# Output products of an attention block in tiles of 128 tokens that cross batch borders, with weights read at a stride of 64 bytes

**Trace summary.** The page is one execution under the profiler, slowest core; times in us unless marked ns, Lnnn a source line. Parts: engine busy times, 40 slices in busy tenths (PEclk is TensorE's granted clock), DMA queues, the critical chain, the costliest instruction groups (busy, mean ns, idle before and its releaser), DMA issues.

```text
span 1740.4 us, 27411 instructions
## 1 busy us (share of the span) xinstructions
PE 1585.3 (91%) x8677; PEld 1233.2 (71%) x8677; DVE 987.4 (57%) x2253; ACT 757.5 (44%) x1895; POOL 679.3 (39%) x556
## 2 busy tenths in 40 slices
PE   6899999899999999999999999999999867777776
PEld 5677777788888888888888788888888743333332
DVE  3556564566666666666666666666666542323322
ACT  2333333655555555555555555555555311111111
POOL 1000000655555555554554555454555212222322
PEclk8999999999999999999999999999999968888888
DMA  7644453214221111121112111211211059988885
GB/s 245 208 162 157 160 171 135 65 46 145 73 62 47 57 59 53 46 61 57 52 46 72 46 51 56 59 48 56 59 50 47 29 173 292 304 285 284 290 290 128
DMA packets 78703, 205.58 MB, mean 118 GB/s; under 512 B 8491, under 2 KB 34373, under 8 KB 71429
## 3 DMA queue, kind: packets, MB, share of 16 engines
q1 hardware_dynamic: 68702, 184.92, 32.6%
q0 software_dynamic: 7264, 18.09, 4.5%
q10 hardware_dynamic: 2630, 1.43, 0.3%
HBM read 150.52 MB, written 53.90 MB: 117 GB/s over the span
## 4 chain that ended last, share of the span: by engine, by line
PE 47%; DMA 16%; DVE 15%; issue 11%; ACT 9%; POOL 1%; DVEq 0%; ACTq 0%; POOLq 0%; SPq 0%
PE bank L1285 36%; DMA out_rows<-ysum,si 13%; ACT prob L779 5%; DVE probTl L914 5%; DVE negmax L904 3%; PE bank L1238 3%; ACT ctxTh L791 2%; DMA f_q<-in_wquery 2%; DVE ctxTl L920 2%; PE bank L1153 1%; DMA xg<-n_rows,gi 1%; PE bank L1384 1%; PE bank L1277 1%; DVE mask L981 1%; ACT qpTh L808 1%
## 5 line engine op out<-in xcount | busy, mean ns | idle before, releaser
L779 ACT ACTIVATE prob<-bank,negmax 128x375 f32<-128x375 f32 x448 | 255.8, 574 | 418.2 <-DVE negmax L904 418.2
L699 POOL TENSOR_TENSOR prob<-prob,rinv 128x1500 f32<-128x1500 f32 x112 | 301.0, 2687 | 258.5 <-DVE rinv L909 258.5
L704 POOL TENSOR_TENSOR qpTl<-qpf,qpTh 128x512 fp32r<-128x512 f32 x112 | 144.3, 1288 | 255.2 <-ACT qpTh L808 255.2
L904 DVE TENSOR_REDUCE negmax<-bank 128x1 f32<-128x375 f32 x448 | 226.8, 539 | 27.6 <-PE bank L1285 19.8
L914 DVE TENSOR_TENSOR probTl<-bank,probTh 125x512 fp32r<-125x512 f32 x336 | 211.1, 684 | 16.3 <-ACT probTh L786 16.0
L920 DVE TENSOR_TENSOR ctxTl<-bank,ctxTh 128x512 fp32r<-128x512 f32 (+1 forms) x128 | 78.5, 624 | 239.0 <-ACT ctxTh L791 239.0
L1285 PE MATMUL bank<-w_oh,ctxTh 128*112 128x512 f32 x512 | 203.2, 397 | 2.9 <-DVE x L939 1.5
L1285 PE MATMUL bank<-w_ol,ctxTh 128*112 128x512 f32 x512 | 202.1, 395 | 0.0
L1285 PE MATMUL bank<-w_oh,ctxTl 128*112 128x512 f32 x512 | 202.0, 395 | 0.0
L786 ACT CAST probTh<-bank 125x512 fp32r<-125x512 f32 x336 | 173.7, 594 | 1.3 <-PE bank L1238 1.3
L1285 PE MATMUL bank<-probTh,kvh 125*128 125x512 f32 (+1 forms) x384 | 148.8, 387 | 26.6 <-DVE kvTl L930 26.6
(11 more groups left out here) (144 smaller groups left out, 2932.3 us busy)
## 6 DMA issues: line engine op xcount, KB each, us to landing
w13s<-in_w SPq DMA_DIRECT2D x32, 1536.0 KB, 7.7
qp_rows<-qst SPq DMA_DIRECT2D x32, 896.0 KB, 4.2
qpf<-qp_rows SPq DMA_DIRECT2D x96, 256.0 KB, 2.7
w2s<-in_w SPq DMA_DIRECT2D x32, 768.0 KB, 10.4
f_q<-in_wquery SPq DMA_DIRECT2D x16, 544.0 KB, 4.1
n_rows<-n2w SPq DMA_DIRECT2D x32, 252.0 KB, 2.4
xs<-in_x SPq DMA_DIRECT2D x32, 224.0 KB, 4.3
x<-in_x SPq DMA_DIRECT2D x32, 224.0 KB, 2.6
```

Of the source, the lines that this page charges most:

```text
L699: nc.gpsimd.tensor_tensor(prob[n % 2][:, :, :], prob[n % 2][:, :, :], rinv[:, n % 2, :].rearrange("s (h l) -> s h l", l=1).broadcast_to([P ...
L704: nc.gpsimd.tensor_tensor(qpTl[n % 2][:, :], qpf[n % 2][:, :], qpTh[n % 2][:, :].bitcast(F32), ALU.subtract).then_inc(q_split, 1)
L779: nc.scalar.activation(prob[n % 2][:, j, :], banks[bank][:, 0:L], ACT.Exp, bias=negmax[:, n % 2, j:j + 1], accum_out=rsum[:, n % 2, j:j + ...
L904: nc.vector.tensor_reduce(negmax[:, n % 2, j:j + 1], banks[bank][:, 0:L], AX.X, ALU.max, negate=True).then_inc(max_done, 1)
```

**Timings so far.**

| what | before |
|---|---|
| median of 3 runs | 1740.47 us (1740.34 to 1740.68) |
| the profiled execution | 1742.28 us, its span 1740.4 us |
| busy: PE, PEld | 1585.3 us (91%), 1233.2 us (71%) |
| busy: DVE, ACT, POOL | 987.4 us (57%), 757.5 us (44%), 679.3 us (39%) |
| output products (three forms, x512 each) | 203.2 + 202.1 + 202.0 us, means 397, 395, 395 ns |
| their weight loads with `ctxTl` | mean 175 ns |
| chain that ended last: PE, DMA, DVE, issue, ACT | 47%, 16%, 15%, 11%, 9% |

**Task.**

```python
def attention(hidden_q, kv_c, Wq, w_kc_q, w_kc_kv, W_qr, W_kr, Wo):      # 16 heads
    q_hk = (hidden_q @ Wq.T).reshape(b, s, H, K)
    q_big = einsum('bshk,hkq->bshq', q_hk, w_kc_q)
    kv_rope = kv_c * cos[None] + rotate_half(kv_c) * sin[None]
    q_r = einsum('bshq,hqr->bhsr', q_big, W_qr)
    k_r = einsum('bld,hdr->bhlr', kv_rope, W_kr)
    attn = softmax(einsum('bhsr,bhlr->bhsl', q_r, k_r))
    ctx_c = einsum('bhsl,bld->bhsd', attn, kv_rope)
    ctx_lat = einsum('bhsd,hkd->bshk', ctx_c, w_kc_kv)
    return ctx_lat.reshape(b, s, H * K) @ Wo.T

x = x + attention(layernorm(x), ctx, ...)
x = x + experts(layernorm(x), ...)      # tokens run through in the order (s, b); 64 places per expert
```

**Modification.** Blocks of 128 tokens run over the batch borders: 28 blocks of four units, each unit 32 tokens x 16 heads. The query tile is put into (token, head) order as it is split, so the context comes out in that order, and the weights of head h are every sixteenth element of `ctxTh`. Residual, normalisation and router act on 128 rows. The count per batch is cut out of the masks of one or two blocks by a product with a shifted identity (`moves`). The loop is written out in full, a whole batch of queries is loaded at once, and one pair of experts is loaded early instead of two.

```diff
-GB = 4
-NG = B // GB
-NU = GB * H * S // UC
+UT = UC // H
+NU = B * S // UT
+TB = B * S // P
+UB = P // UT
...
+def pieces(n):
+
+    b, q = divmod(UT * n, S)
+    if q + UT <= S:
+        return [(b, 0, q, UT)]
+    return [(b, 0, q, S - q), (b + 1, S - q, 0, UT - S + q)]
...
+def loop_steps():
...
+    for t in range(NU + 9):
...
+        summed, normed, routed, ended = (block_at(lag) for lag in (9, 10, 11, 12))
+        k, quarter = divmod(t - 6, UB)
...
+                if ended is not None:
+                    s += [("count", b) for b in range(B) if (S * b + S - 1) // P == ended]
...
+            if 0 <= k < TB:
+                s.append(("out", (k, quarter * BLK + j)))
...
-        ctxTh = sm("ctxTh", [P, H * S], F32R)
-        ctxTl = sm("ctxTl", [P, H * S], F32R)
+        ctxTh0, ctxTl0 = sm("ctxTh0", [P, P, H], F32R), sm("ctxTl0", [P, P, H], F32R)
...
-        EARLY = 2
+        EARLY = 1
...
+        def by_token(t, at, w):
+
+            return t[:, :, at:at + w].rearrange("p h q -> p q h")
+
+        def ctx_place(t, n):
+
+            return t[n // UB % 2][:, n % UB * UT:(n % UB + 1) * UT, :]
...
-            region_steps("head", 0, body_steps(True, False))
-            with eng.Fori(1, NG - 1) as g:
-                region_steps("body", g, body_steps(False, False))
-            region_steps("last", NG - 1, body_steps(False, True))
+            region_steps("loop", 0, loop_steps())
...
+            def load_tile(b):
+                sp.dma_start(qpf[b % 2][:, :, :], qp_rows[b].rearrange("p (h s) -> p h s", h=H)).then_inc(qp_in[b % 2], 16)
...
 # GpSimd, the lower part of the queries
-                    nc.gpsimd.tensor_tensor(qpTl[n % 2][:, :], qpf[n % 2][:, :], qpTh[n % 2][:, :].bitcast(F32), ALU.subtract
-                                            ).then_inc(q_split, 1)
+                    for b, at, q, w in pieces(n):
+                        c = slice(at * H, (at + w) * H)
+                        last = nc.gpsimd.tensor_tensor(qpTl[n % 2][:, c].rearrange("p (q h) -> p q h", h=H),
+                                                       by_token(qpf[b % 2], q, w),
+                                                       qpTh[n % 2][:, c].bitcast(F32).rearrange("p (q h) -> p q h", h=H),
+                                                       ALU.subtract)
+                    last.then_inc(q_split, 1)
...
 # ScalarE, the upper part of the queries and of the context
-                    for _, at, c, w in halves(n):
-                        last = nc.scalar.copy(ctxTh[:, c:c + w], banks[bank][:, at:at + w])
-                    last.then_inc(ctx_upper, 1)
+                    nc.scalar.copy(ctx_place(ctxTh, n), banks[bank][:, :].rearrange("p (q h) -> p q h", h=H)
+                                   ).then_inc(ctx_upper, 1)
...
-                    nc.scalar.copy(qpTh[n % 2][:, :], qpf[n % 2][:, :]).then_inc(q_upper, 1)
+                    for b, at, q, w in pieces(n):
+                        act.wait_ge(qp_in[b % 2], (b // 2 + 1) * 16)
+                        last = nc.scalar.copy(qpTh[n % 2][:, at * H:(at + w) * H].rearrange("p (q h) -> p q h", h=H),
+                                              by_token(qpf[b % 2], q, w))
+                    last.then_inc(q_upper, 1)
...
 # TensorE, the output products and the counts
-                    c = slice(h * S, (h + 1) * S)
-                    last = split(banks[OUT][0:S, :], [(ctxTh[:, c], ctxTl[:, c], w_oh[:, h, :], w_ol[:, h, :])],
-                                 h == 0, h == H - 1)
+                    last = split(banks[OUT][:, :], [(ctxTh[k % 2][:, :, h], ctxTl[k % 2][:, :, h], w_oh[:, h, :],
+                                                     w_ol[:, h, :])], h == 0, h == H - 1)
                     if h == H - 1:
                         last.then_inc(ready[OUT], 1)
+                elif kind == "count":
+                    k, o = divmod(S * n, P)
...
+                    both = o + S > P
+                    last = nc.tensor.matmul(banks[bank][0:S, 0:E], moves[:, P + o:P + o + S], mask[k % 2][:, :],
+                                            start=True, stop=not both)
+                    if both:
+                        last = nc.tensor.matmul(banks[bank][0:S, 0:E], moves[:, o:o + S], mask[(k + 1) % 2][:, :],
+                                                start=False, stop=True)
+                    last.then_inc(ready[bank], 1)
```

More of the change, by code:

```diff
@@ L47, with first_unit, last_unit, block_at @@
 AHEAD = ("kvtr", "kvsplit", "qsplit")
-BELOW = 39500
+BELOW = 43200
 NS, NT, T0, ACC, OUT = 3, 3, 3, 6, 7
[L53 to L77, removed]
-    s = []
[L81 to L97, removed]
+def pieces(n):
[3 more added lines that the diff above has]
+    return [(b, 0, q, S - q), (b + 1, S - q, 0, UT - S + q)]
+def first_unit(b):
+    return b * S // UT
+def last_unit(b):
+    return ((b + 1) * S - 1) // UT
+def loop_steps():
+    s = []
+    for t in range(NU + 9):
+        def block_at(lag):
+            k, r = divmod(t - lag, UB)
+            return k if r == 0 and 0 <= k < TB else None
+        keys = [i for i in range(1, B) if first_unit(i) - 2 == t]
+        summed, normed, routed, ended = (block_at(lag) for lag in (9, 10, 11, 12))
+        k, quarter = divmod(t - 6, UB)
+        s += [("rope", i) for i in keys]
         for j in range(BLK):
@@ L100, in body_steps @@
                 s += [("scores", (t, j)), ("exp", (t, j))]
-            if j == 1 and (t + 1 < NU or not last):
+            if j == 0:
+                if routed is not None:
+                    s.append(("logits", routed))
+                if ended is not None:
+                    s += [("count", b) for b in range(B) if (S * b + S - 1) // P == ended]
+            if j == 1 and t + 1 < NU:
                 s.append(("qsplit", t + 1))
-            s += [("out", (t - 3, *heads[k])) for k in range(j * len(heads) // BLK, (j + 1) * len(heads) // BLK)]
             if j == 2 and normed is not None:
                 s.append(("ln2b", normed))
-            if j == 1 and routed is not None:
-                s.append(("logits", routed))
-            if j == 2 and has(t - 2):
+            if 0 <= k < TB:
+                s.append(("out", (k, quarter * BLK + j)))
+            if j == 2 and 0 <= t - 2 < NU:
                 s.append(("ctx", t - 2))
+            if j == 2 and routed is not None:
+                s.append(("route", routed))
             if j == 3 and t < NU:
                 s += [("rinv", t), ("norm", t)]
-        if routed is not None:
-            s.append(("route", routed))
         if summed is not None:
             s.append(("ln2a", summed))
-        for c in range(LB):
-            if has(t - 1):
-                s.append(("tr", (t - 1, c)))
+        if 0 <= t - 1 < NU:
+            s += [("tr", (t - 1, c)) for c in range(LB)]
         if normed is not None:
             s.append(("n2tr", normed))
-        if keys_at(2) is not None:
-            s += [("kvtr", keys_at(2)), ("kvsplit", keys_at(2))]
+        s += [(kind, i) for i in keys for kind in ("kvtr", "kvsplit")]
     return s
@@ L181, in put @@
             count[bank] += 1
-        loop = name in ("head", "body", "last")
+        loop = name == "loop"
         def s_bank():
@@ L195, in region @@
                 put((kind, *n), s_bank())
-            elif kind in ("fa", "fo", "logits"):
+            elif kind in ("fa", "fo", "logits", "count"):
                 put((kind, n, 0), s_bank())
@@ L210, in region @@
                 put((kind, n, 0), ACC)
-            elif kind == "out" and n[2] == 0:
-                put((kind, n[1], 0), OUT)
+            elif kind == "out" and n[1] == 0:
+                put((kind, n[0], 0), OUT)
             elif kind == "bank":
@@ L245, in attention_then_experts @@
     plan.region("plast", project_steps(False, True), 1)
-    plan.region("head", body_steps(True, False), 1)
-    plan.region("body", body_steps(False, False), NG - 2)
-    plan.region("last", body_steps(False, True), 1)
+    plan.region("loop", loop_steps(), 1)
     NQR = 4
@@ L254, in attention_then_experts @@
                 + [("bank", (1 + E // NPL, OUT))], 1)
-    outs_before = plan.before("head", 0, OUT)
+    outs_before = plan.before("loop", 0, OUT)
     UP, HTR, GTR, DOWN = 0, 2, 4, 6
@@ L306, in attention_then_experts @@
         kvTh1, kvTl1 = am("kvTh1", [P, LE], F32R), am("kvTl1", [P, LE], F32R)
[L307 to L310, removed]
+        qpf = [am(f"qpf{i}", [P, H, S]) for i in range(2)]
+        n2w = am("n2w", [P, ROW])
         negmax = am("negmax", [P, 2, BLK])
@@ L317, in attention_then_experts @@
         rs1 = am("rs1", [S, 2])
[L318 to L328, removed]
+        st2 = am("st2", [P, 6])
+        mv2 = am("mv2", [P, 2, 2])
+        ve2 = am("ve2", [P, 1])
+        rs2 = am("rs2", [P, 2])
+        negm = am("negm", [P, 1])
+        e8 = am("e8", [P, 8])
+        se = am("se", [P, 1])
+        rse = am("rse", [P, 1])
+        mask = [am(f"mask{i}", [P, E], BF16) for i in range(2)]
```

(134 more changed lines are left out.)

107 lines of the change are left out of this document (36 added, 71 removed).

**Estimate beforehand.** TensorE was taken to set the attention loop's pace, busy 193.06 of 200 us. From 1740.5 us, minus 44 for output products, plus 6 for the expert pair and 1 for the tail, came 1704 us, range 1692 to 1750.

**Outcome.** The kernel now needs 5.0% more time.

The changed kernel takes 1827.2 us (median of 4, 1822.7 to 1830.6) beside 1740.4 us: a ratio of 1.050, with a 95% interval of 1.047 to 1.054. It is 5% slower. The profiled execution has a span of 1822.9 us.

What follows compares the result with a forecast made beforehand.

Steps and rivals of the forecast that it cites:

- The step that failed: Attention loop: TensorE, busy 193.06 of 200 us, sets the pace; DVE, ACT and POOL have room for query copies and batch counts.
- four rounds of normalisation and router less: Attention loop: four rounds of normalisation and router fall away, taken to pay for the new count products; no net time.
- The saving of output products: Attention loop: 1344 output matmuls instead of 1536, starting 0.23 us apart; 192 x 0.23 = 44 us less.
- That the strided load lasts at most 0.17 us: Output products' weight loads, one element per 64 bytes: at most 0.17 us, under the 0.23 us slot, so expected hidden.
- a row of 12 transpositions: Trace before: 12 transpositions, each loading 125 packed columns, take 1.47 us; so a packed load fits in about 0.12 us.
- The way to end slower that the prediction named: Output products: fp32 strided loads of 0.30 us outlast their slots; 94 us return, about 1798 us; chance of slower overall 0.25.
- The expert pair that is loaded later: Final stage, DMA 85% busy: one pair less loaded early, 2.36 MB at 265 GB/s, up to 8.9 us, taken as 6.
- The longer start and drain: End of the loop: the last block's 48 output products drain alone, but are moved work; 1 us for the longer tail.

**Why the prediction was wrong.**

The prediction was 1704 us, faster, by 44 us less work of output products. The kernel took 1827 us, 5% more.

**The main cause of the loss is where the count and router products stand in the step.** The count, which is new on TensorE, took one of the three score banks at the beginning of the step, behind the transpositions and the first scores, where DVE and so the exponentials lag; TensorE then waited 2.0 to 2.7 us per block of 128 tokens for an exponential, 49.1 us in 900. The router's products, which in the kernel before stood behind the second output product of the step, now came before ScalarE had copied their input, 22.6 us of waits in 900. With both moved to later places in the step and the count to another bank, and strided loads and casts kept, the kernel took 1732.9 us instead of 1827.2, which takes back all of the loss and leaves it 0.4% faster than before (95% interval 0.2 to 0.7%). Moving the count alone to the end of the step gave 1774.5 us, and 1761.8 when it stayed in a score bank; the router was not moved alone. A group is 128 query rows, 448 of them in the loop: TensorE's idle time per group went from 0.074 us before to 0.242 after; times 448 these are 75 of the 80 us by which the loop grew.

**The step that failed** was "a TensorE slot saved is time saved, and the softmax engines have room for the less regular copies of the query tiles and for the batch counts". It was read off busy shares, 133, 111 and 105 us of 200, and these did not become full. What counted was the order on each engine: DVE does the routing and three transpositions' lower parts before the next maximum, which in the step read from the trace began 3.6 us after the scores it belongs to, and a new product that takes a bank at that point hands this delay to TensorE. The count products were put at nothing, as paid for by four rounds of normalisation and router less. Each is a row of some 0.2 us, but where they stood they caused a wait of 2.0 to 2.7 us per block.

**The saving of output products** was predicted as 44 us, 0.098 us per group, and none of it was seen: 0.815 us per group before and after. With count and router moved, without the long waits, it was 0.057, so 25 us. Two things took the rest. A strided load is not hidden everywhere: the first of a triple is loaded behind a matmul of 376 columns, and the slot of that first product is 0.28 us, not 0.23; with count and router moved and the weights read from neighbouring elements (packed), the products came to 0.711 us per group instead of 0.758, 21 us. And in the changed kernel the waits brought the granted clock down: with packed weights the same products took 0.772 us there at a mean granted clock of 0.95, and 0.711 with count and router moved, at 1.00.

**That the strided load lasts at most 0.17 us** was scaled from a load of 32 bf16 columns, and was wrong in size: the trace shows 0.30 to 0.32 us (and 0.20 for a packed load, which the prediction put at about 0.12 from a row of 12 transpositions). The way to end slower that the prediction named, such loads of 0.30 us that bring back 94 us, did not happen either: these loads last that long, but the slots are 0.28, 0.24 and 0.24 us. Packed weights made the changed kernel no faster, 1834.6 us.

The Trainium skill says in "SBUF — State Buffer", section "Door 1: The DMA port swizzle", that an access that goes to another 16-byte line each time pays a penalty. The trace agrees: 197 ns packed, 301 to 321 ns with one element in 64 bytes. What that costs is read from the distance of the starts: 0.01 us per load behind 512 columns, 0.05 behind 376.

**The last of the saved work was worth little here.** In the kernel with count and router moved, packed weights took 0.047 us per group off the products, 21 us in all, and the loop ended 3 us earlier: the waits for DVE and ACT grew by 0.030 us per group, and the slots of the other products by 0.009.

**The expert pair that is loaded later** was priced at 6 us. Behind the loop the kernel took 343.9 us before and 346.4 after; in the profiles of the six experiments, which all load one pair early, it was 343.1 to 353.5 us. The 6 us lie inside that spread, but no run shows the pair by itself. **The longer start and drain**, priced at 1 us, were too small: with count and router moved a group takes 0.060 us less than before, 27 us in 448 groups, and the loop ended only 16.7 us earlier, which leaves some 10 us. From the start of the last scores to the end of the loop that kernel took 39.2 us, where it had been 30.8; part of that is output products that moved there. So of the 29 us between the 1704 predicted and the 1732.9 of that kernel, some 17 are saving not seen in the groups, 9 the start and drain, and 2 the time behind the loop.

**What to carry to other kernels.**

A small product that is put into a tuned loop is to be priced by the bank it takes and by what the engines that free the next bank have before them at that point, not by its own length or by their busy share: here products of 0.2 us caused waits of 2.0 to 2.7 us. Where a change that should save work costs time, look first at the waits that are new, once per block or iteration, and move what stands there before touching the data layout. And a further saving on TensorE can go into its waits for the others: of the last 0.047 us per group saved here, 0.030 did.

**What the runs showed of the hardware.**

The granted clock fell behind the long waits. In the changed kernel the rows behind a wait of 2.42 us are these (timeline of PE):

```profile
652.69 0.68 PE L1273 MATMUL bank<-kvTh,qpTh 128*128 128x376 f32 x1 [2.42 <-ACT prob L766]
...
653.79 0.63 PE L1273 MATMUL bank<-w_oh,ctxTh 128*128 128x512 f32 x1
654.22 0.63 PE L1273 MATMUL bank<-w_ol,ctxTh 128*128 128x512 f32 x1
654.65 0.63 PE L1273 MATMUL bank<-w_oh,ctxTl 128*128 128x512 f32 x1
655.08 0.52 PE L1273 MATMUL bank<-kvTh,qpTh 128*128 128x376 f32 x1
...
656.31 0.40 PE L1273 MATMUL bank<-w_ol,ctxTh 128*128 128x512 f32 x1
656.54 0.39 PE L1273 MATMUL bank<-w_oh,ctxTl 128*128 128x512 f32 x1
```

512 columns take 0.43 us there, the rate of 1.2 GHz, and 0.23 us again from 656.31 on. The window of these rows shows the granted clock at 0.50:

```profile
653.00:656.00 3.00, 3.00 (x9) 2.71 (x9) 0.45 (x2) 0.00 (x0) 2.45 (x5) 0.50 0.00 0
```

So such a wait is paid twice: the triple at 653.79 takes 1.29 us instead of 0.76. Over 400 to 1300 us the granted clock was 1.00 before, 0.97 after, 0.95 with packed weights, and 1.00 with count and router moved, where waits of up to 1.8 us were left. The Trainium skill says in "TensorE: Matmul & The Clock Gate", section "What's actually happening", that the clock has two states, 1.2 and 2.4 GHz. The rows agree: by an estimate from these two figures 512 columns take 0.43 and 0.21 us, and the rows have 0.43 us at a granted clock of 0.50 and 0.23 at 1.00.

ScalarE's cast of 128 x 512 fp32 took 617 ns from packed columns and 1117 ns with a step of 448 bytes. GpSimd's subtraction took 1289 ns with both inputs packed and 1541 ns with that step in one of them. With count and router moved, the weight loads of the output products took 300 to 321 ns at a stride of 64 bytes and 188 to 189 ns packed.
